# NF4 look-up by four alternating in-place stages in place of six planes and their sums

**Profile.** One profiled execution on the slowest core, in us unless ns is written; L12 is line 12 of the kernel. 1 busy time (PEld: TensorE's weight loads), 2 busy tenths in 40 slices (PEclk: granted clock), 3 DMA queues, 4 the chain that ended last, 5 costly groups with the idle time before them and its releaser, 6 DMA issues.

```text
span 632.6 us, 4696 instructions; the slowest of 8 cores (623.4 to 632.6 us)
## 1 busy us (share of the span) xinstructions
PE 496.5 (78%) x1436; PEld 260.9 (41%) x1436; DVE 511.3 (81%) x501; ACT 352.3 (56%) x366; POOL 461.9 (73%) x212
## 2 busy tenths in 40 slices
PE   0126699497485977956899999999996999886877
PEld 0123355243232433432455555555453555443433
DVE  3799954758999999834899999798889678798890
ACT  0104034552743344415889887877877757767860
POOL 0565233983976878513899989898989779899991
PEclk9999889799697978778688888888998999989889
DMA  5999969600212122129244324443443343444440
GB/s 111 339 341 219 147 117 299 202 1 1 67 15 64 53 68 66 33 71 247 72 130 130 119 90 131 133 133 116 118 130 98 106 139 111 124 130 138 125 123 13
DMA packets 28057, 77.04 MB, mean 122 GB/s; under 512 B 4192, under 2 KB 9696, under 8 KB 27952
## 3 DMA queue, kind: packets, MB, share of 16 engines
q1 hardware_dynamic: 25424, 73.60, 40.3%
q0 software_dynamic: 2608, 3.15, 3.6%
HBM read 77.15 MB, written 2.73 MB: 126 GB/s over the span
## 4 chain that ended last, share of the span: by engine, by line
PE 24%; DMA 9%; DVE 7%; POOL 7%; ACT 4%; issue 3%; SPq 1%; DVEq 0%; POOLq 0%
PE nf_acc L1222 20%; DMA nf_codes<-in_codes 9%; ACT un_pool L255 3%; PE nf_acc L1240 3%; POOL un_pool L281 2%; POOL un_pool L284 2%; DVE nf_rise L312 1%; DVE nf_rise L304 1%; DVE nf_slot L302 1%; POOL w_attn L322 1%; POOL un_pool L322 1%; POOL nf_slot L322 1%; ACT nf_rise L255 1%; DVE nf_slot L299 1%; DVE w_attn L302 1%
## 5 line engine op out<-in xcount | busy, mean ns | idle before, releaser
L255 ACT ACTIVATE un_pool<-nf_codes,offs 128x1024 f32<-128x1024 int32 (+1 forms) x117 | 120.6, 1094 | 67.3 <-DMA nf_codes<-in_codes 64.8
L281 POOL TENSOR_TENSOR un_pool<-un_pool 128x1024 f32<-128x1024 f32 (+1 forms) x46 | 110.9, 2411 | 41.3 <-ACT un_pool L255 41.0
L255 ACT ACTIVATE nf_rise<-nf_codes,offs 128x1024 f32<-128x1024 int32 (+1 forms) x117 | 118.8, 1067 | 1.7 <-DVE nf_z L1199 1.7
L1022 PE MATMUL ly_pO<-w_attn,ly_xnt 128*128 128x512 f32 x256 | 117.9, 620 | 1.8 <-ACT ly_xnt L859 1.5
L284 POOL TENSOR_TENSOR un_pool<-un_pool 128x1024 f32<-128x1024 f32 (+1 forms) x46 | 106.1, 2307 | 6.6
L1222 PE MATMUL nf_acc<-w_gu,w_attn 128*128 128x410 f32 x240 | 105.8, 605 | 2.9 <-DVE nf_eye L1186 2.9
L1022 PEld LDWEIGHTS ly_pO<-w_attn,ly_xnt 128*128 128x128 f32 x256 | 51.1, 202 | 64.4 <-issue 63.6
L1222 PEld LDWEIGHTS nf_acc<-w_gu,w_attn 128*128 128x128 f32 x240 | 54.3, 228 | 49.9 <-issue 46.2
L255 ACT ACTIVATE un_pool<-un_pool,offs 128x1024 f32<-128x1024 int32 x42 | 45.0, 1137 | 39.0 <-DVE un_pool L312 38.5
L1240 PE MATMUL nf_acc<-nf_x,w_attn 128*128 128x410 f32 x144 | 54.0, 529 | 4.3 <-POOL w_attn L322 4.3
L322 POOL TENSOR_TENSOR w_attn<-w_attn,nf_absmax 128x1024 f32<-128x1024 f32 (+1 forms) x18 | 55.6, 3088 | 0.7 <-DVE w_attn L314 0.7
(11 more groups left out here) (189 smaller groups left out, 835.4 us busy)
## 6 DMA issues: line engine op xcount, KB each, us to landing
nf_codes<-in_codes SPq DMA_DIRECT2D x31, 512.0 KB, 4.8
nf_absmax<-in_absmax SPq DMA_DIRECT2D x62, 256.0 KB, 3.9
w_attn<-in_aw SPq DMA_DIRECT2D x16, 512.0 KB, 14.3
w_attn<-in_am SPq DMA_DIRECT2D x8, 512.0 KB, 19.2
un_pool<-in_codes SPq DMA_DIRECT2D x7, 512.0 KB, 5.9
un_pool<-in_absmax SPq DMA_DIRECT2D x14, 256.0 KB, 4.3
nf_codes<-in_codes SPq DMA_DIRECT2D x8, 384.0 KB, 4.6
nf_absmax<-in_absmax SPq DMA_DIRECT2D x16, 192.0 KB, 3.4
```

What stands on the lines that cost most here:

```text
L255: return nc.scalar.activation(dst[:, 0:n], source(u, 0)[0][:, 0:n], ACT.Relu, scale=NQ["hinges"][k][0], bias=offs[:, k:k + 1])
L281: nc.gpsimd.tensor_tensor(fall0, fall0, fall1, ALU.add).then_inc(fall_part, 1)
L1022: last = mm(o[:, half], x[:, k], w_attn[n // 2][:, k, HALF * half:HALF * (half + 1)], start=(k == 0), stop=(k == KC - 1))
```

**Starting point.**

| | us |
|---|---|
| time, median of 3 runs | 633.41 (631.36 to 633.52) |
| span of the profiled execution, slowest of 8 cores | 632.6 (the cores: 623.4 to 632.6) |
| busy: TensorE, VectorE, GpSimd, ScalarE | 496.5, 511.3, 461.9, 352.3 |
| in the chain that ended last: wait for the first code load of the last stage | 13.94, from 282.81 |
| in that chain: TensorE's product of one up unit, from 311 to 436 us | 6.73 |

**Computes.**

```python
def dequant_nf4(codes, absmax, shape):                 # codes 0..15, blocks of 64
    return (NF4[codes] * jnp.repeat(absmax, 64)).reshape(shape)

h = concat([tok_mixer(x), txt], axis=1)                # 1024 columns; 410 rows on each core
h = h + layernorm(h) @ masked(w_attn0).T
h = h + int8_swiglu(layernorm(h))                      # 512 hidden
h = h + layernorm(h) @ masked(w_attn1).T + bias
x1 = layernorm(h)
x2 = relu(x1 @ w_up + b_up + x1 @ up_a @ up_b)         # w_up: NF4, 1024 x 2752
h = h + x2 @ w_down + b_down + x2 @ down_a @ down_b    # w_down: NF4, 2752 x 1024
```

**Modification.** The look-up becomes a chain of four stages on one working buffer: ScalarE bends the value with a leaky rectifier (Prelu with scale, bias and leak), and VectorE takes the maximum or minimum of that and the code plus an offset. GpSimd keeps only the product with the block maxima. Four units instead of seven are unpacked in the layers. In the last stage the working buffers are three in PSUM, and the stages of different units are interleaved (lags 0, 0, 1, 2). The low-rank factors and the biases are loaded at the end of the layers, and their product runs ahead of the first unit's. PLACE has new numbers for all tasks of the layers, and two mixer tasks are split in two.

```diff
-AHEAD = 7
+AHEAD = 4
...
+KINKS = (1, 2, -2, -3, -4, 3, -1, 4)
+STAGES = len(KINKS) // 2
...
+    def bend(i):
+        def do(u):
...
+            if i == 0:
+                nc.scalar.wait_ge(loaded[stage][0][c], 16 * loads)
+                if before is not None:
+                    nc.scalar.wait_ge(limited[-1], before + 1)
+            else:
+                nc.scalar.wait_ge(limited[i - 1], u + 1)
+            nc.scalar.activation(work[:, 0:n], (codes if i == 0 else work)[:, 0:n], ACT.Prelu, scale=scale,
+                                 bias=offs[:, i:i + 1], alpha=leak).then_inc(bent[i], 1)
...
+    def limit(i):
+        def do(u):
...
+            nc.vector.wait_ge(bent[i], u + 1)
+            if last and u >= len(slots):
+                nc.vector.wait_ge(used, u - len(slots) + 1)
+            nc.vector.scalar_tensor_tensor(out=(slots[u % len(slots)] if last else work)[:, 0:n], in0=codes[:, 0:n], scalar=offset,
+                                           in1=work[:, 0:n], op0=ALU.add, op1=op).then_inc(limited[i], 1)
...
-    def fall_planes(u):
-    def rise_planes(u):
-    def falling(u):
-    def sums_begin(u):
-    def sums_end(u):
...
     HERE = UNITS - AHEAD
-    LAG = 2
+    LAGS = (0, 0, 1, 2)
...
-        unpack["slots"].extend(b.bitcast(F32) for kind in unpack["ahead_in"] for b in kind)
-        unpack["slots"].extend(sb(f"slot{i}", [P, D]) for i in range(4))
-        unpack["beside_in"][0].extend(sb(f"codes{i}", [P, D], I32) for i in range(3))
+        unpack["beside_work"].extend(pb(f"work{i}", [P, D]) for i in range(3))
+        unpack["slots"].extend(unpack["spare"])
+        unpack["beside_in"][0].extend(sb(f"codes{i}", [P, D], I32) for i in range(4))
...
+        def stages(do):
+            return [here(do[i], LAGS[i]) for i in (0, 3, 2, 1)]
...
-            run_steps([here("fall_planes"), (-1, 3, lora_high), (-1, 1, lora_z), here("rise_planes"), by_step(hidden_step, HJ, hidden), (-z2_step, 1, lora_z2),
-                       by_step(out_step, KC, output)])
+            lora_high(0, 0, 0)
+            bends = stages(unpack["bend"])
+            run_steps([bends[0], (0, 1, lora_z), *bends[1:], (0, 2, lambda n, q, i: lora_high(n + 1, q, i)),
+                       by_step(hidden_step, HJ, hidden), (-z2_step, 1, lora_z2), by_step(out_step, KC, output)])
...
-            run_steps([here("falling"), here("times_absmax", -1)])
+            run_steps([here(unpack["times_absmax"], LAGS[-1])])
...
-                if j == 0:
-                    lora_z()
                     pe.wait_ge(z_ready, 1)
...
-            pe.wait_ge(eye_ready, 1)
+            lora_z()
             for j in range(HJ):
                 up(j)
+            pe.wait_ge(eye_ready, 1)
...
-            layers(nc, io, ident, ident32, ones_blocks, h0, hs, (w_attn0, w_attn1), w_gu, xt, unpack)
+            layers(nc, io, ident, ident32, ones_blocks, h0, hs, (w_attn0, w_attn1), w_gu, xt, unpack, load_lora)
```

More of the change, by code:

```diff
@@ L75, in run_steps, with nf4_chain, through @@
                 do(s + off, (s + off) % 2, (s + off) // 2)
-def nf4_constants():
-    def line(c):
+KINKS = (1, 2, -2, -3, -4, 3, -1, 4)
+STAGES = len(KINKS) // 2
+def nf4_chain():
+    def through(c):
         s = NF4[c + 1] - NF4[c]
[L86 to L99, removed]
+        return s, NF4[c] - s * c
+    unit = 0.5
+    lines = {0: through(7), -1: through(6), -2: through(4), -3: through(2), -4: through(0),
+             1: through(9), 2: through(11), 3: through(13), 4: (unit, 1.0 - 15 * unit)}
+    bends = []
+    for i, kink in reversed(list(enumerate(KINKS))):
+        side = 1 if kink > 0 else -1
+        inner, outer = lines[kink - side], lines[kink]
+        at = (outer[1] - inner[1]) / (inner[0] - outer[0])
+        value, ratio = inner[0] * at + inner[1], outer[0] / inner[0]
+        if i % 2 == 0:
+            lines = {k: (s / ratio, value + (o - value) / ratio) if side * k >= side * kink else (s, o)
+                     for k, (s, o) in lines.items()}
+        bends.insert(0, (kink, ratio, value, outer))
+    slope, offset = lines[0]
+    leaks, limits = [], []
+    for (kink, ratio, value, _), (kink_d, _, _, outer) in zip(bends[0::2], bends[1::2]):
+        lead, leak = (ratio, 1.0 / ratio) if kink > 0 else (1.0, ratio)
+        leaks.append((lead * slope / outer[0], lead * (offset - value) / outer[0], leak))
+        limits.append(((outer[1] - value) / outer[0], ALU.max if kink_d > 0 else ALU.min))
+        slope, offset = outer[0], value
+    return dict(unit=slope, leaks=leaks, limits=limits)
+NQ = nf4_chain()
 WU = 1.0 / NQ["unit"]
@@ L120 @@
[L120 to L133, removed]
@@ L166 @@
[L166 to L171, removed]
+    "mixer": (105, 186, 218, 248, 417, 477, 524, 604),
+    "sum_mask": (139, 173, 311, 323, 338, 351, 363, 376, 707, 720, 732, 745, 757, 770, 782, 829),
+    "moments0": (152, 586, 843, 863),
+    "sum_blocks": (153, 187, 324, 337, 352, 392, 396, 428, 894),
@@ new lines @@
+    "switch": (171, 308, 336, 388, 391, 412, 414, 474, 900),
+    "inverse_root0": (172, 606, 863, 883),
+    "mask_off": (178, 322, 342, 418, 438, 458, 478, 498, 910, 930, 959, 1024, 1044, 1064, 1084, 1104),
+    "block_sines": (248,),
+    "position_turns": (248,),
+    "position_magnitudes": (285,),
+    "load_ffn": (389,),
+    "normalise0": (393, 655, 882, 936),
+    "turn_rows0": (413, 698, 902, 1072),
+    "copy_rows0": (430, 715, 918, 1118),
+    "position_sines": (476,),
+    "position_exps": (496,),
@@ new lines @@
+    "projection0": (518, 754, 932, 1130),
+    "block_factors": (532,),
+    "right_factors": (562,),
+    "start_left_factors": (563,),
+    "mixer_half": (659, 714),
+    "add_projection0": (674, 903, 1079, 1274),
+    "moments1": (687, 916, 1092, 1301),
+    "take_rows": (700, 754),
+    "inverse_root1": (708, 950, 1124, 1323),
+    "normalise_ffn": (726, 960, 1141, 1333),
+    "smooth": (740, 979, 1155, 1347),
+    "amax_and_scales": (795, 1025, 1205, 1410),
+    "to_integers": (830, 1060, 1286, 1446),
@@ new lines @@
+    "bend0": (878, 1129, 1491, 1555),
+    "turn_quantised": (917, 1270, 1345, 1492),
+    "copy_turned": (955, 1287, 1371, 1524),
+    "limit0": (970, 1146, 1504, 1678),
+    "bend1": (990, 1173, 1526, 1699),
+    "limit1": (1003, 1186, 1596, 1770),
+    "bend2": (1024, 1206, 1619, 1790),
+    "limit2": (1059, 1240, 1659, 1807),
+    "gate_and_up": (1088, 1302, 1392, 1539),
+    "bend3": (1106, 1260, 1679, 1828),
+    "scale_gate_up": (1131, 1356, 1459, 1615),
+    "silu": (1154, 1372, 1503, 1632),
@@ new lines @@
+    "gate_times_up": (1199, 1391, 1534, 1640),
+    "clip": (1259, 1445, 1557, 1755),
+    "smooth_inter": (1275, 1460, 1573, 1793),
+    "amax_inter": (1322, 1488, 1631, 1879),
+    "limit3": (1336, 1386, 1717, 1846),
+    "to_integers_inter": (1346, 1510, 1646, 1894),
+    "turn_inter": (1387, 1582, 1796, 1997),
+    "copy_turned_inter": (1405, 1591, 1802, 2033),
+    "times_absmax": (1407, 1477, 1737, 1866),
+    "down_product": (1435, 1607, 1808, 2050),
+    "scale_down": (1475, 1645, 1865, 2083),
@@ new lines @@
+    "add_ffn": (1502, 1660, 1891, 2098),
+    "moments2": (1538, 1698, 1924, 2131),
+    "inverse_root2": (1558, 1718, 1944, 2151),
+    "normalise2": (1572, 1736, 2014, 2159),
+    "turn_rows2": (1592, 1780, 2034, 2238),
+    "add_bias": (1592, 1762, 2034, 2179),
+    "copy_rows2": (1608, 1802, 2051, 2255),
+    "projection2": (1640, 1841, 2098, 2267),
+    "add_projection2": (1789, 1982, 2239, 2408),
+    "moments3": (1827, 1995, 2252, 2421),
+    "inverse_root3": (1847, 2015, 2272, 2441),
+    "normalise3": (1893, 2051, 2280, 2449),
@@ L172 @@
+    "turn_rows3": (1981, 2082, 2407, 2469),
+    "copy_rows3": (1998, 2099, 2424, 2485),
 }
@@ L208, in unpacker @@
     sem = lambda n: ctx.enter_context(nc.semaphore("un_" + n))
-    ring = lambda n, count, s, d=F32: [sb(f"{n}{i}", s, d) for i in range(count)]
     pool = sb("pool", [P, 9 * D])
     take = carve(pool)
-    buffers = [take([D]) for _ in range(6)]
+    ahead_work, spare = [take([D]) for _ in range(2)], [take([D]) for _ in range(4)]
     ahead_in = [take([D]).bitcast(I32) for _ in range(2)], [take([D])]
-    beside_in = [], []
-    beside_rise = [], [], []
-    loaded = [[[sem(f"{n}{stage}_{i}") for i in range(3)] for n in ("codes_loaded", "absmax_loaded")] for stage in range(2)]
@@ L217, in unpacker @@
[L217 to L231, removed]
-        stage, n = (0, u) if u < AHEAD else (1, u - AHEAD)
-        ring = (ahead_in, beside_in)[stage][what]
-        return ring[n % len(ring)], loaded[stage][what][n % len(ring)], n // len(ring) + 1, u - len(ring) if n >= len(ring) else None
+    beside_in, beside_work = ([], []), []
@@ new lines, in unpacker, with turn_in @@
+    loaded = [[[sem(f"{n}{stage}_{i}") for i in range(4)] for n in ("codes_loaded", "absmax_loaded")] for stage in range(2)]
+    bent = [sem(f"bent{i}") for i in range(STAGES)]
+    limited = [sem(f"limited{i}") for i in range(STAGES)]
+    unpacked, used = sem("unpacked"), sem("used")
```

(127 more changed lines are left out.)

82 lines of the change are left out of this document (13 added, 69 removed).

**Predicted.** The prediction took VectorE's queue to bound the layers and TensorE, at its granted clock, to bound the last stage after the change. Its sum was 633 - 25 (layers) - 8 (hand-over) - 5 (last stage) = 595 us, range 573 to 618.

**After the run.** The changed kernel takes 599.71 us (593.94 to 606.21, 4 runs) against 633.46 us. That is 33.8 us less, and inside the predicted range of 573 to 618.

What follows compares the result with a forecast made beforehand.

Steps and rivals of the forecast that it cites:

- The layers: Layers, 150 to 250 us: VectorE sets the pace; the change takes some 35 us off it, 25 us counted as real.
- The hand-over: Start of last stage: TensorE's first product waits behind first code load and low-rank operands, 14 us gap; 8 us counted.
- The last stage: Last stage: unpacking falls to near 5.3 us a unit, TensorE needs about 6.9 for an up unit; 5 us counted.
- The forecast's clock: Last stage: TensorE kept full is granted 0.80, so its work takes 329 us; 5 us counted with a clock nearer 0.82.
- The way to the slower side: Last stage: ScalarE near 2 us a pass, a unit over 8 us, kernel near 645 us; chance of slower 0.06.

**Why the prediction was right, and where its sum was not.**

The main cause of the measured 33.8 us is the cheaper look-up. In the profiled execution, by the median of the cores, it gives 22 us in the down products, which no longer wait for unpacked weights, and 19 us in the layers, where seven units of five VectorE passes became four units of four. The hand-over gives 9 us, of which about 7 were shown to be the early low-rank work. Some 17 us are given back: 6 by the new order of the layers, 11 in the up products and behind them, where TensorE now waits for ScalarE's rectifiers. 22 + 19 + 9 - 17 = 33, near the forecast of 38 (25 in the layers, 8 at the hand-over, 5 in the last stage). The terms were off in both directions, the layers by 12 us too much and the last stage by 6 or more too little, so that the sum came this close was in part luck.

The layers, forecast 25 us, measured 13.2. The mechanism was right: VectorE was busy 98% from 150 to 250 us, and with the passes of the seven units cut to 8 columns the layers ended 33.9 us earlier. With the same cut in the changed kernel they still ended 14.9 us earlier, so the change took away 19.0 us of that cost. Of the 12 us that the forecast had too much, 6 are this work (19.0 against 25) and 6 the new order, for which it had no term of its own: with no unpacking in either kernel, it is 5.8 us slower than the old one. One place of it is seen in the trace after (start us, us, engine):

```profile
50.43 10.23 DVE L490 TENSOR_SCALAR un_pool<-un_pool,ly_late 128x2048 f32<-128x2048 f32 x1
...
52.05 7.53 POOL L362 TENSOR_TENSOR w_attn<-w_attn,ly_late 128x1024 f32<-128x1024 f32 x4
```

and before, where a product of GpSimd lay beside the pass for its first microsecond only, then in the run with the pass moved ahead of GpSimd's products:

```profile
46.77 2.03 DVE L505 TENSOR_SCALAR un_pool<-un_pool,ly_late 128x2048 f32<-128x2048 f32 x1
...
47.54 1.28 DVE L490 TENSOR_SCALAR un_pool<-un_pool,ly_late 128x2048 f32<-128x2048 f32 x1
```

The pass ends 1.1 us after GpSimd's four products. It took 10.2 us on six of the eight cores, 4.7 and 6.6 on the others. Moved ahead of those products it took 1.28 us, but the layers ended only 2.2 us earlier; the first projection behind GpSimd's products then started at 58.1 instead of 50.8 us (medians of the cores). The other 3.6 us of the order's loss weren't found. The Trainium skill's page "SBUF — State Buffer" (section on SBUF's two separate sides) says that VectorE in a two-port mode and GpSimd share a port pair as an exclusive lock, and the loser blocks for the whole instruction; 10.23 us beside GpSimd against 1.28 us alone agrees with it, and here the pass was held through four products back to back.

The hand-over, forecast 8 us, measured 9.0 from the first product of the last stage to the end of the first unit. The size was right, but what waited was another product. The forecast had TensorE's first product wait behind the first code load and the low-rank operands. In the trace before, that product starts at 279.4 us on core 6, since its unit was unpacked ahead. What waited was the low-rank product that closes the first unit: ScalarE scaled its factors (line 1149) only behind the first passes of the next unit, and these waited for the load (start us, us, what):

```profile
282.81 13.94 DMA nf_codes<-in_codes
...
297.83 2.17 ACT un_pool L255 x2
300.00 0.53 ACT nf_lb L1149
...
302.60 0.52 PE nf_acc L1227
```

Put back alone, the late low-rank work made the stretch 20.1 us instead of 13.2, with nothing made up in the up products; the other 2 us of the 9 weren't traced. The kernel took 602.6 us instead of 599.7, with overlapping intervals. Cores that ran the down products in the same 129.4 us took 332.2 us for the last stage (median) with the late work, 318.0 to 322.7 with the early one, so on them the loss reaches the end.

The last stage, forecast 5 us, measured 11.3 (22.0 in the down products less 10.7 ahead of them), and 18 to 23 on the four cores whose down products kept a clock of 1.00. Here the reasoning failed. It said that TensorE, once kept full, is granted only 0.80, and that the work of 264 us at full clock then takes 329 us, hardly less than before. That carried the clock of the up products over to the down products. After the change the down products keep TensorE full, and on four of the eight cores they run at 1.00 in 129.4 us; the kernel before, with its last stage's passes cut to 8 columns, shows the same 129.4 us against 157.9. What the down products lost before was 22 us of waits, on unpacked weights above all, and a clock of 0.94 around them. The forecast's clock was not far off everywhere: on the other four cores of the changed kernel's profile the full TensorE was granted 0.81 from 460 to 520 us, and 1.00 from 530 us on.

It also said that TensorE becomes the bound all through. In the up products it mostly did not: they took 149.8 us against 147.0. The change had ScalarE rectify five products in six unpacking steps, where it had been five in four, and the forecast had no term for that. On the slowest core TensorE waited 13.1 us for these rectifiers, and 8.0 us more ahead of the low-rank product. Only on two cores, with a clock of 0.81, were the waits among the up products as short as 0.8 and 2.2 us. With one rectifier in every step, the up products took 143.2 us (median). On the four cores at 0.81 TensorE was never idle and took 144 to 145, or 6.9 us a unit, as the forecast had it; the other four, at 0.86, took 138. So for the up products the clock is the next limit, as it said, but on most cores the order of the steps stood ahead of it.

The way to the slower side, ScalarE near 2 us for each pass because the eight passes alternate, did not come: the leaky rectifier took 1.08 us, VectorE's pass 1.22 us, and ScalarE waited for VectorE 0.6 us in all ahead of 96 of its passes.

**What to carry to other kernels.**

A granted clock belongs to the stretch and the core where it was read: carry it to no other product without looking at that product's own rows, on every core. When unpacking gets cheaper, look for everything else that is tied to its steps; here the rectifiers placed among them held 16 us, more than the layers gained. Cutting the columns of a helper's passes, with all waits and places kept, prices it in each stage separately, and shows an order's own cost once it is done to both kernels. But it leaves other numbers in the operands: the up products of the last stage then had a clock of 0.96 instead of 0.81, so a time of TensorE's own in such a run isn't put down to the passes.

**What the runs showed of the hardware.**

Under full load TensorE's granted clock differs by product, by core and in time, with much the same work beside it. In the run with one rectifier per step, TensorE of core 4 was busy without a break in both stretches: 0.82 in the up products, 0.99 in the down products, with VectorE busy 70% and 59% beside them. But the product alone does not settle it. In the profile of the changed kernel, cores 2, 3, 6 and 7 ran the down products at 0.81 from 460 to 520 us and at 1.00 from 530 to 570, with TensorE full in both stretches; cores 0, 1, 4 and 5 had 1.00 in both. What sets the stretches apart wasn't tried; the down products multiply rectified values, of which some can be zero. The Trainium skill's page "TensorE: Matmul & The Clock Gate" (section "Seeing it yourself") tells of a third state at 13/16 of the clock in kernels that run on all cores, which depends on the data and takes a whole die; the rows near 0.81 agree with that state, but not with the whole die (cores 0 to 3, or 4 to 7), as cores 2 and 3 were at 0.81 while 0 and 1 were at 1.00. No run here isolates the data.
